# Windowed attention: the preceding tile's values by one matmul for four heads instead of one matmul per head

## The diff under test

The preceding tile's last 32 keys are laid out again so that four heads share one matmul. Per head parity e and half r, `v_prev` holds the 32 x 64 values of four heads one under the other on 128 partitions, and `diag` holds their 32 x 32 weights as the blocks of a 128 x 128 diagonal. One matmul then gives the four heads' 32 columns each, written with a stride into the first 32 columns of the four blocks of the bank. Both tiles are filled by SyncE's DMAs: four for `diag` beside three (before: four) for `band`, and four for `v_prev`, for each tile that has a predecessor or a successor in its layer. GpSimd zeroes `diag` once; `band` loses its fifth block. The copy of v waits for `v_prev`'s DMAs, and for the values of one tile earlier than it did.

```diff
--- before.py
+++ after.py
@@ -390,7 +390,11 @@
         srec = sb("srec", [P, HEADS])
         prob = sb("prob", [P, 2, HEADS, 2 * W])
         probT = sb("probT", [P, 2, 2, HEADS, W])
-        band = sb("band", [P, 2, P // W + 1, HEADS, W])
+        band = sb("band", [P, 2, P // W, HEADS, W])
+
+
+        v_prev = sb("v_prev", [P, 2, 2, 2, HD])
+        diag = sb("diag", [P, 2, 2, 2, PAIRS // 2, W])
         o_sb = sb("o_sb", [P, PAIRS, P])
         x1 = sb("x1", [P, 1 + N])
         cen_sq = sb("cen_sq", [P, P])
@@ -422,7 +426,12 @@
         ZEROED = 5
 
         band_moved = [sem(f"band_moved{par}") for par in range(2)]
-        MOVED = 16 * (P // W)
+        MOVED = 16 * (P // W - 1)
+        v_prev_moved = [sem(f"v_prev_moved{par}") for par in range(2)]
+        diag_moved = [sem(f"diag_moved{par}") for par in range(2)]
+
+        not_first = lambda n: sum(k % TILES != 0 for k in range(n % 2, n + 1, 2))
+        not_last = lambda n: sum(k % TILES != TILES - 1 for k in range(n % 2, n + 1, 2))
 
         def wait(eng, s, value):
             if value > 0:
@@ -449,10 +458,22 @@
                         sp.wait_ge(band_zeroed, 1)
                     wait(sp, valued, 2 * (n - 1))
                     par = n % 2
-                    for wd in range(P // W):
-                        rows = slice(W * wd, W * wd + W)
-                        keys = slice(W * ((wd - 1) % 4), W * ((wd - 1) % 4) + W)
-                        sp.dma_start(band[keys, par, wd if wd else P // W], probT[rows, par, 0]).then_inc(band_moved[par], 16)
+                    for wd in range(1, P // W):
+                        rows, keys = slice(W * wd, W * wd + W), slice(W * (wd - 1), W * wd)
+                        sp.dma_start(band[keys, par, wd], probT[rows, par, 0]).then_inc(band_moved[par], 16)
+                    if n % TILES:
+                        for g in range(4):
+                            heads = probT[0:W, par, 0].rearrange("k (e r g) q -> k e r g q", e=2, r=2)
+                            sp.dma_start(diag[W * g:W * g + W, par, :, :, g], heads[:, :, :, g]).then_inc(diag_moved[par], 16)
+
+                def move_values(n):
+
+                    sp.wait_ge(v_out, 2 * n + 2)
+                    wait(sp, valued, 2 * n)
+                    for g in range(4):
+                        heads = v_sb[P - W:P, n % TILES].rearrange("k (r g d) -> k r g d", r=2, g=4)
+                        sp.dma_start(v_prev[W * g:W * g + W, n % 2].rearrange("k r e d -> k r (e d)"),
+                                     heads[:, :, g]).then_inc(v_prev_moved[n % 2], 16)
 
                 def weights(layer, step):
                     if not 2 <= layer < DEPTH:
@@ -474,6 +495,8 @@
                 def period(m):
                     if live(m - 2):
                         move_bands(m - 2)
+                        if (m - 2) % TILES < TILES - 1:
+                            move_values(m - 2)
                     weights(m // TILES + 1, m % TILES)
                     weights(m // TILES, TILES + m % TILES)
 
@@ -550,13 +573,17 @@
                               slice(HD * (PAIRS * r + 2 * p + e), HD * (PAIRS * r + 2 * p + e) + HD))
                              for p in range(PAIRS // 2) for e in range(2)]
                     for p, e, rows, h, cols in heads:
-                        mm = pe.matmul(ps_vo[rows, P * p:P * p + P], v_sb[:, c, cols], band[:, n % 2, 0:P // W, h, :],
+                        mm = pe.matmul(ps_vo[rows, P * p:P * p + P], v_sb[:, c, cols], band[:, n % 2, :, h, :],
                                        start=(p == 0), stop=(c == 0), skip_group_check=True)
                     if c:
 
-                        for p, e, rows, h, cols in heads:
-                            mm = pe.matmul(ps_vo[rows, P * p:P * p + W], v_sb[P - W:P, c - 1, cols],
-                                           band[P - W:P, n % 2, P // W, h, :], start=False, stop=True, skip_group_check=True)
+                        if r == 0:
+                            pe.wait_ge(v_prev_moved[(n - 1) % 2], 64 * not_last(n - 1))
+                            pe.wait_ge(diag_moved[n % 2], 64 * not_first(n))
+                        for e in range(2):
+                            rows = slice(HD * e, HD * e + HD)
+                            mm = pe.matmul(ps_vo[rows, :].rearrange("d (p q) -> d p q", q=P)[:, :, 0:W], v_prev[:, (n - 1) % 2, r, e, :],
+                                           diag[:, n % 2, e, r], start=False, stop=True, skip_group_check=True)
                     mm.then_inc(valued, 1)
 
                 def attn_out(n):
@@ -641,7 +668,9 @@
 
                 def v_copy(n, h):
                     act.wait_ge(v_proj, 2 * n + h + 1)
-                    wait(act, valued, 2 * (n - TILES + 2))
+                    wait(act, valued, 2 * (n - TILES + 1))
+                    if n >= TILES and n % TILES < TILES - 1:
+                        wait(act, v_prev_moved[n % 2], 64 * not_last(n - TILES))
                     act.activation(v_sb[:, n % TILES, N * h:N * h + N], ps_vo[:, :], ACT.Copy).then_inc(v_out, 1)
 
                 def turned_out(n, x):
@@ -798,6 +827,8 @@
                     dve.wait_ge(scaled, n + 1)
                     wait(dve, band_own, P // W * (n - 1))
                     wait(dve, band_moved[n % 2], MOVED * (n // 2))
+                    if n > 1:
+                        wait(dve, diag_moved[n % 2], 64 * not_first(n - 2))
                     dve.transpose(probT[:, n % 2].rearrange("p w h q -> p h w q"),
                                   prob[:, n % 2].rearrange("p h (w k) -> p h w k", w=2)).then_inc(flipped, 1)
 
@@ -913,6 +944,7 @@
                         make_tables(lay(m) + 1)
 
                 make_tables(0)
+                pool.memset(diag[:, :, :, :, :, :], 0.0)
                 pool.memset(band[:, :, :, :, :], 0.0).then_inc(band_zeroed, 1)
                 periods(period)
```

## The computation

```python
DIM, DEPTH, HEADS, DIM_HEAD, WINDOW = 128, 6, 16, 64, 32
def local_attention(q, k, v):              # q, k, v: b, h, n, d
    bq, bk, bv = (t.reshape(b, h, nw, w, d) for t in (q, k, v))
    def look(t):                           # each window of 32 sees the one before and itself
        p = jnp.pad(t, ((0, 0), (0, 0), (1, 0), (0, 0), (0, 0)))
        return jnp.concatenate([p[:, :, :nw], p[:, :, 1:]], axis=3)
    bk2, bv2 = (look(bk), look(bv))
    sim = jnp.einsum('bhwie,bhwje->bhwij', bq, bk2) * QK_SCALE
    sim = jnp.where(mask, -jnp.finfo(sim.dtype).max, sim)
    attn = jax.nn.softmax(sim, -1)
    out = jnp.einsum('bhwij,bhwje->bhwie', attn, bv2)
for i in range(DEPTH):
    x = attn_layer(shift_tokens(x), ...) + x      # out @ Wo
    x = ffn_layer(shift_tokens(x), ...) + x       # layer norm, gated GELU
```

## Baseline

| | us |
|---|---|
| median of 3 runs | 627.67 (624.18 to 640.68) |
| the profiled execution's own time | 625.81 |
| its span (slowest core; the eight are 615.5 to 623.7) | 623.7 |
| TensorE matmul busy | 521.8 (84%) |
| VectorE busy | 466.4 (75%) |
| ScalarE busy | 427.8 (69%) |
| GpSimd busy | 351.0 (56%) |

### One profiled run, no edit

One profiled execution on the slowest core, in us unless ns is written; L12 is line 12 of the kernel. 1 busy time (PEld: TensorE's weight loads), 2 busy tenths in 40 slices (PEclk: granted clock), 3 DMA queues, 4 the chain that ended last, 5 costly groups with the idle time before them and its releaser, 6 DMA issues. The chain is left out here.

```text
span 623.7 us, 15909 instructions; the slowest of 8 cores (615.5 to 623.7 us)
## 1 busy us (share of the span) xinstructions
PE 521.8 (84%) x6460; PEld 362.3 (58%) x6460; DVE 466.4 (75%) x737; ACT 427.8 (69%) x755; POOL 351.0 (56%) x203
## 2 busy tenths in 40 slices
PE   3357779999989999899998999899998675688864
PEld 2123356666667666577666666676666563464533
DVE  3645777888878998788888888788985315889933
ACT  3243467888878898688887888788986533176853
POOL 0066787776678767766777766787672101134420
PEclk9977789999999999999999999999998775788757
DMA  4910000420004221121123221000200003000010
GB/s 104 296 68 2 5 14 19 95 54 19 19 33 96 53 57 53 31 80 46 49 53 95 53 58 27 28 17 19 57 19 19 18 1 77 1 0 2 2 30 16
DMA packets 15193, 27.80 MB, mean 45 GB/s; under 512 B 4112, under 2 KB 8208, under 8 KB 14352
## 3 DMA queue, kind: packets, MB, share of 16 engines
q1 hardware_dynamic: 15120, 26.79, 16.6%
HBM read 20.36 MB, written 0.13 MB: 33 GB/s over the span
## 5 line engine op out<-in xcount | busy, mean ns | idle before, releaser
L891 POOL TENSOR_TENSOR wa_qks<-wa_qkn,wa_tab_s 128x512 f32<-128x512 f32 x96 | 147.9, 1563 | 87.7 <-DVE wa_qkn L765 87.7
L897 POOL TENSOR_TENSOR wa_qkc<-wa_qkc,wa_qks 128x1024 f32<-128x1024 f32 x48 | 113.1, 2356 | 28.3 <-DVE wa_qkc L774 24.4
L759 DVE TENSOR_REDUCE wa_ssq<-wa_sq 128x16 f32<-128x1024 f32 x48 | 58.4, 1216 | 45.8 <-ACT wa_sq L640 45.8
L670 ACT ACTIVATE wa_band<-wa_probT 32x512 f32<-32x512 f32 x96 | 60.2, 628 | 27.6 <-DVE wa_probT L801 25.8
L774 DVE TENSOR_TENSOR wa_qkc<-wa_qkn,wa_tab_c 128x1024 f32<-128x1024 f32 x48 | 73.5, 1531 | 0.9
L497 PE MATMUL wa_ps_q<-st_qkv,XS 128*128 128x512 f32 x96 | 52.8, 677 | 8.0 <-DVE XS L835 3.2
L553 PE MATMUL wa_ps_vo<-wa_band,wa_v_sb 128*64 128x128 f32 x768 | 54.3, 285 | 0.4 <-ACT wa_band L670 0.4
L508 PE MATMUL wa_ps_vo<-st_qkv,XS 128*128 128x512 f32 x96 | 51.6, 619 | 2.2 <-ACT wa_v_sb L645 2.2
L901 POOL TENSOR_TENSOR wa_prob<-wa_prob,wa_srec 128x1024 f32<-128x1024 f32 x24 | 45.8, 1909 | 13.2 <-DVE wa_srec L794 13.2
L567 PE MATMUL wa_ps_t<-wa_o_sb,st_o 128*128 128x128 f32 x384 | 49.8, 286 | 1.4 <-ACT wa_o_sb L676 1.4
L640 ACT ACTIVATE wa_sq<-wa_ps_q 128x1024 f32<-128x1024 f32 x24 | 24.6, 1026 | 38.1 <-PE wa_ps_q L497 38.1
(11 more groups left out here) (182 smaller groups left out, 1125.3 us busy)
## 6 DMA issues: line engine op xcount, KB each, us to landing
st_qkv<-in_w_qkv SPq DMA_DIRECT2D x6, 1024.0 KB, 7.2
wa_band<-wa_probT SPq DMA_DIRECT2D x96, 64.0 KB, 2.0
st_qkv<-in_w_qkv SPq DMA_DIRECT2D x6, 512.0 KB, 4.6
st_o<-in_w_o SPq DMA_DIRECT2D x6, 512.0 KB, 5.1
st_up<-in_w_up SPq DMA_DIRECT2D x6, 384.0 KB, 3.9
st_down<-in_w_down SPq DMA_DIRECT2D x6, 192.0 KB, 3.8
st_gain<-in_qk_gain SPq DMA_DIRECT2D x6, 128.0 KB, 3.3
X<-in_x SPq DMA_DIRECT2D x4, 64.0 KB, 2.9
```

The lines of the kernel that those rows point to most:

```text
L670: act.activation(band[rows, n % 2, wd], probT[rows, n % 2, 1], ACT.Copy).then_inc(band_own, 1)
L759: dve.tensor_reduce(ssq[:, x, :], sq[:, x], AX.X, ALU.add).then_inc(ssq_done, 1)
L891: last = pool.tensor_tensor(qks[:, x, :, to], qkn[:, x, :, src], table, ALU.mult)
L897: pool.tensor_tensor(qkc[:, x], qkc[:, x], qks[:, x], ALU.add).then_inc(rotated, 1)
```

## Forecast, written ahead of the run

VectorE's chain to XS, not TensorE, was taken to set the period, so most of about 14 us saved TensorE work becomes waiting; about -1 us from 625.81 profiled and 627.67 median gave 626 us, 8 times in 10 between 621 and 631.

## Timing with the edit

Change in run time: -0.51%.

| | before | after |
|---|---|---|
| median of 20 runs, us | 627.12 | 623.62 |
| range, us | 624.18 to 640.68 | 619.77 to 641.74 |
| the profiled execution's own time, us | 625.81 | 622.0 |
| its span on the slowest core, us | 623.7 (core 7) | 620.2 (core 2) |
| TensorE matmul busy, us | 521.8 | 504.7 |

The ratio of the times is 0.9949, with a 95% interval of 0.9931 to 0.9967: 0.5% faster, about 3.2 us. TensorE's matmul time on the slowest core went down by 17.1 us (521.8 - 504.7), so four fifths of it did not reach the end.

A forecast was written before the change was run, and what follows sets the result against it.

The forecast's parts named there:

- The step that carried the forecast: Steady periods: 17.68 us without the small matmuls, 17.69 us with them, so the saving becomes TensorE's wait for VectorE's XS.
- The price of the matmuls: TensorE, per half of eight heads: 0.65 us becomes about 0.27 us, 0.38 us less; about 14 us over 18 tiles at most.
- The term for the last two tiles: Last two periods, where no new tile is projected: may give back 2 x 0.76 us at most.
- The slack of the DMAs: DMAs behind the transpose: four took 2.36 us, values started 4.9 us after they landed; even a doubled batch lands in time.

## Afterwards

### Why the prediction was right, and which of its steps missed

The prediction said: no change beyond 2%, 626 us, 621 to 631, because the work taken from TensorE turns into waits. Measured were 623.62 us after and 627.12 us before, ratio 0.9949 (0.9931 to 0.9967). Its sum was about -1 us; the gain was three times that, which the range was wide enough to hold.

**The main cause of the outcome.** Of the 18 tiles that have the new matmuls, 16 give nothing, as TensorE waits for VectorE in their place; the gain of 0.5% is made in the last two, after the last projection. With the new form everywhere but there, the ratio was 0.9994 (0.9967 to 1.0022); with it there alone, 0.9948 (0.9897 to 0.9998). That interval would not decide by itself, but the end of the stack was that of the changed kernel there. Of the two, tile 22 gives nothing either (14.83 us from its values to tile 23's in the kernel before, 14.73 to 14.91 after). The rest, from tile 23's values to the end of the stack, took 16.1 to 19.2 us before and 15.2 to 15.4 us after, and on the slowest core (19.2 to 15.4) the greater part of that is not the matmuls that were saved, which come to 0.7 us a tile, but TensorE's clock. With matmuls of no use put into TensorE's waits at the end, the old form kept a granted clock of 1.00 there, took 15.1 us for the same stretch, and the kernel's ratio was 0.9905 (0.988 to 0.993).

**The step that carried the forecast held.** It read two neighbouring periods (from one tile's values to the next tile's) of the kernel before: one ran all the matmuls in question in 17.69 us, the other none of them in 17.68 us, with a wait for XS, the next tile's input, which VectorE writes, in their place. After the change the same two took 17.67 and 17.67 us, and the 20 periods between tiles 1 and 21 took 362.5 to 362.9 us against 362.6 to 363.0. TensorE's waits for XS and for hid, the gated hidden layer, rose from 5.7 to 15.3 us. That VectorE's chain does the absorbing was tested by shortening it, with its subtraction of the row maximum made for 4 of 16 heads only and the others left out: the old form then took 359.2 us over these periods and the new one 357.6, 1.7 us apart, where they had differed by nothing. It is a small share of what was set free. In one period of four XS bound again, because another operation of VectorE, a product, took 2.25 us where it took 1.39 beside the old form; in another TensorE stood idle for 0.34 us before the turn of k, and what it waited for there stays open.

**The price of the matmuls was right.** A half of eight heads was to save 0.38 us. Between 100 and 460 us, at a granted clock of 1.00 throughout, TensorE's busy time went from 343.37 us (core 7 before) to 332.14 us (core 2 after), 11.2 us less for the 30 halves of 15 tiles, 0.37 us each. The rest of the 17.1 us in the page lies in the drain and behind it, where the clock differs too.

**The term for the last two tiles was wrong.** It was "2 x 0.76 us at most", priced from rows at a granted clock of 1.00, and it gave both tiles the same. Tile 22 gave nothing, because TensorE's wait for x, the residual sum that VectorE writes, grew behind its values from 1.89 to 2.52 us. Tile 23 gave more than the term: on the slowest core the time from tile 21's values to the end of the stack went from 50.9 us (before) to 47.3 us (after), 3.5 us, which is the whole difference of the spans, 623.7 and 620.2 us. Before, TensorE was busy for only 2.5 and 2.7 of 5 us in the windows from 485 and from 490 us, and the granted clock was 0.50 in the one from 495 us; a half's own values then cost 1.98 us instead of 1.09, and the last up projection 1.62 us instead of 0.91. The windows of the clock lay in the trace and were not read for the one place where the change was said to count. After the change the clock falls at the same place (0.56 from 495 us), but it is back at 1.00 from 500 us and stays there until 510. The Trainium skill, "TensorE: Matmul & The Clock Gate", section "What's actually happening", says that the throttled clock is the default and that activity releases it; the traces agree, with 0.50 granted after the sparse stretch, and 1.00 throughout once the waits were filled.

**The slack of the DMAs was misread.** The prediction took 2.36 us in the row of four DMAs as the time until they had landed, and found 4.9 us of slack. That is the time to issue them; each lands 2.0 us after its issue, so the last landed near 335.3 us (331.48 + 2.36 - 0.57 + 2.0), 3.4 us ahead of the values. After the change, seven take 4.4 us to issue (core 7):

```profile
330.91 1.80 SPq L463 DMA_DIRECT2D wa_band<-wa_probT  x3
332.76 2.55 SPq L467 DMA_DIRECT2D wa_diag<-wa_probT  x4
```

The last weights are on the diagonal near 336.6 us, and the matmul that needs them starts at 339.05 us on that core: with 2.4 us to spare, "in time" held nearly everywhere, the exceptions being one wait each on two cores (0.91 us at 358 us and 0.45 us at 356). In the drain it did not hold: four of eight cores waited 0.16 to 0.23 us for these DMAs in tile 22, and with the waits of the drain filled all eight waited 0.65 to 1.37 us in tile 23, about as much as the matmuls save there (2 x 0.37 us) or more.

**What stays open.** The shorter last stretch (from tile 23's values to the end of the stack) is seen in 23 of the 24 cores' traces that have the new form in the last tiles (15.2 to 15.8 us, one of 17.7), against 16.1 to 19.2 us on all 20 with the old form and no filling. Which part of the change moves the end of the half clock, the shorter matmuls or the later start of others, was not isolated. Nor does every core gain by it. On the four cores that were the fastest before, the rest of the program behind the stack took 106.0 us, and after the change it takes 108.0 to 108.3 on all eight: core 2 before and core 1 after have spans of 615.5 and 615.6 us, with a mean granted clock of 0.77 and 0.71 behind the stack. The kernel is faster because the cores that took longest before, 622.0 to 623.7 us, had 108.2 to 108.4 us there already. They were also the ones with 16.8 to 16.9 us from tile 21's values to tile 22's, at a granted clock of 0.71 from 470 us on core 7; the other four took 15.4 to 15.5 us. After the change only the slowest core has such a stretch (17.2 us), with the new form in the last two tiles alone three cores have it (16.9). Whether the change has a part in how many cores meet it, and in the clock behind the stack, stays open too.

### What to carry to other kernels

Before you price a saving, look for a period of the same kernel that lacks the work in question: if it is as long as the others, the saving will become a wait, however full the engine looks. Price the drain of a pipeline on its own, at the clock that its rows show; there matmuls lie on the path, and a clock that has fallen makes all of them longer (1.98 us instead of 1.09), so that filling TensorE's waits at the end gave more (ratio 0.9905) than the change did (0.9949). When many small DMAs replace a few, count issue time for each and landing after the last.

### What the runs showed of the hardware

- TensorE's clock in a drain. On core 7 before, TensorE was busy for 2.5 and 2.7 of 5 us in two windows, and then the granted clock was 0.50; sixteen instructions of 128 columns then took 1.98 us instead of 1.09. Filling the waits of the last two periods with matmuls of no use, 34 in all, kept it at 1.00 to the end of the stack on all eight cores and made the whole kernel 0.95% faster.
- Two engines on one pair of ports. In the runs with the short subtraction, at the same place of the period, VectorE's product took 1.39 us while GpSimd's pair of products beside it took 3.50 us, and 2.25 us while GpSimd's took 2.50: one waits for the other. On core 0 the second of GpSimd's pair started 0.26 us after VectorE's product in the first case and 0.10 us ahead of it in the second: the later one lost. The Trainium skill, "SBUF — State Buffer", section "SBUF: two separate sides", says that a VectorE instruction with two SBUF inputs and a GpSimd instruction that reads SBUF share a pair of ports, which the one that starts first holds for the whole instruction; the traces agree, as the loser's extra time (0.86 and 1.0 us) changed sides and the sum stayed near 4.8 us.
- DMAs of 128-byte runs (16 KB each) landed in 1.9 us at the median, as did those of 512-byte runs (32 KB), against 2.0 us for 64 KB; SyncE needed 0.6 us at the median to issue each of them.
